# Vision-transformer block on one core: input loads cut into smaller parts in order of use, and the patch tiles opened one half step earlier

## Chip, cores and metric

One core of a Trainium2 chip runs the whole program. The metric is the device time of one execution in microseconds (us), from repeated runs of the same program; lower is better.

## What is computed

The reference embeds 32 images of 3 x 96 x 96 into 38 tokens each (one extra token, one class token, 36 patches) and applies one attention block and one feed-forward block. Cut to what matters:

```python
patches = _patchify(x)                                  # 32 x 36 x 768
proj = einsum('bnk,dk->bnd', patches, W) + b            # 768 -> 256
out = concatenate([cls, proj]) + pos_embedding          # 37 tokens
h = concatenate([cls_tok, out])                         # 38 tokens of 256
h = h + attn(layernorm(h))    # q, k, v through a latent of 64; 16 heads of 16; causal softmax
h = h + ffn(layernorm(h))     # s = x Win + b; relu(s*W1 + b1) summed with W2; times Wout + bout
```

All products are float32.

## The kernel before

The 1216 tokens (32 x 38) lie in ten tiles of up to 128 tokens (TS, TN, lines 40 and 41). The attention works by groups of four images (eight groups, `q`) and by units of two images (sixteen units, `u`); the feed-forward part works by chunks of one or two tiles.

**Tile front end.** For each tile t TensorE (PE) multiplies the pixels by the token weights, six parts of 128 rows each, in `patches` (L736 to L741; two matmul instructions per part, so 12 for a tile and 6 for half of one). GpSimd (POOL) has added the two halves of the token table in `add_table` (L230 to L232). VectorE (DVE) adds both in `add_h` (L550), takes statistics in `stats1` (L556), POOL makes the reciprocal deviation in `rstd_1` (L241, through L234 to L239), DVE normalizes in `normalize1` (L563), PE transposes in `xn_transposes` (L743, L747) and ScalarE (ACT) keeps the result in `keep_xnT` (L397). POOL's `add_bproj` (L247) prepares the residual. The second layer norm has the same shape: `residual2` (L602), `rstd_2`, `normalize2` (L612, L615), `xn2_transposes` (L847), and `result` (L618) adds the last product.

**Attention.** `latents(q)` (L750 to L758) needs the transposed tiles of its group, and `V_kept` of the group before, since the bank is shared; `queries_keys` (L761), `values` (L776, L781), `scores(u)` (L786, L800), `softmax(u)` on DVE (L580 to L590), the exponential on ACT (L420), `p_transposes` (L806), `attend(u)` (L816, L827), `weighted_values(u)` on DVE (L592 to L600: a reciprocal and a product that makes `y`), `y_transposes(u)` (L833, L836), `project` (L840). `spread_v` (L569) on DVE spreads the values of a group into the block form.

**Order.** There is no scheduler: each engine has an order written out by hand, a head part and then `half(u)` for u = 0 to 15, and engines meet only through semaphores. On PE a half step is, in this order: `values(q+1)` (odd u), `y_transposes(u-1)`, `p_transposes(u)`, `queries_keys(q+1)` (even u), a product or transposes of the feed-forward side, `scores(u+1)`, the transposes and the second half of a patch tile, `attend(u)`, the first half of a patch tile, `latents(q+2)` (odd u). In DVE's half step the softmax comes before `normalize2`, then `add_h` and `stats1` of an opened tile, then `weighted_values(u)`. PE works in its order: a wait at `y_transposes` holds everything behind it.

Which tile is opened where stands in one table and is read by PE, ACT and DVE: at the end of step u the first half of `OPENED[u]`, in step u+1 the second half, `add_h` and `stats1`, in step u+2 `normalize1`, transposes and `keep_xnT`. Tiles 0 to 4 are made in the head; tile 5 has its first half in the head and its second in half step 1.

```python
OPENED = {2: 6, 4: 7, 6: 8, 8: 9}
```

**Loads.** Two queues issue the loads: SyncE (SP, L209 to L220) and ACT (L389 to L393). SP issues the pixels of tile 0 in two parts of 192 KB (rows of 1.5 KB), two of six parts of the token weights (256 KB, rows of 2 KB), pixels of tile 1 (384 KB), table of tile 1 (256 KB), then pixels and table of tiles 2, 3, 4, `ffn_w`, and the rest. ACT issues the other four parts of the weights in two loads, table of tile 0, `small` (constants, 106 KB) and `att_w` (448 KB). On PE the first tile is split into three pairs of parts, each behind its own semaphore (L884 to L891).

## Time and profile before

| quantity | us |
|---|---|
| median of 3 runs | 150.4 |
| lowest and highest | 149.42, 150.68 |
| the profiled execution's own time | 150.52 |
| its span, first to last instruction | 148.2 |

The rows further down come from the profiled execution; their times start at the beginning of its span. PE is the matmul part of TensorE and PEld its weight loads. A row of the chain or of the timeline gives start, duration, engine, what is written and the line. "x6" counts instructions. A bracket at the end of a row gives the idle time of the engine before it and what ended it.

### The profile page before, as it was taken

The page shows a single profiled execution, that of the slowest core. Times are in us where ns is not written, and L with a number is a line of the kernel's source. Part 1 is how long each engine was busy: PE and PEld are TensorE (multiplying, and loading weights), DVE is VectorE, ACT ScalarE, POOL GpSimd, SP SyncE. Part 2 cuts the span into 40 slices and gives each one's busy share as a digit, 9 for nine tenths or more (in the row PEclk, how much of TensorE's full clock was granted, in tenths as well). Part 3 has the DMA queues.
Part 4 walks back from the last instruction along what each step waited for, and adds up shares of the span by engine and source line. Part 5 has one row for each costly group of instructions (what it writes and reads, how often), then busy time and mean ns, then how long its engine had stood idle before and what let it go on. Part 6 is the DMA issues. An engine that isn't in the chain of part 4 may idle for free.

```text
span 148.2 us, 3404 instructions
## 1 busy us (share of the span) xinstructions
PE 133.7 (90%) x1346; PEld 100.6 (68%) x1346; DVE 91.7 (62%) x204; ACT 71.9 (49%) x171; POOL 66.7 (45%) x101
## 2 busy tenths in 40 slices
PE   6879999699999999999999999989997698997771
PEld 2458876476777777687778767757774575886760
DVE  3045559747947748586785958397796857626511
ACT  1201132274372477657336533878869485534910
POOL 0035869700425061528604402045699995409800
PEclk9999999999999999999999999999999999999999
DMA  5999996000000000000000010000000102001101
GB/s 121 362 405 406 405 395 257 0 0 4 0 2 4 0 2 4 2 0 4 0 0 4 0 35 4 0 0 4 2 0 4 35 0 97 13 0 38 71 20 33
DMA packets 5255, 10.15 MB, mean 68 GB/s; under 512 B 568, under 2 KB 2168, under 8 KB 5240
## 3 DMA queue, kind: packets, MB, share of 16 engines
q1 hardware_dynamic: 4520, 8.59, 15.4%
q10 hardware_dynamic: 720, 1.35, 2.9%
q8 instruction: 10, 0.16, 0.5%
q14 instruction: 5, 0.04, 0.1%
HBM read 8.69 MB, written 1.25 MB: 67 GB/s over the span
## 4 chain that ended last, share of the span: by engine, by line
PE 63%; POOL 12%; DVE 8%; ACT 7%; DMA 5%; issue 2%; SPq 1%
PE bank L739 15%; PE bank L870 6%; PE bank L827 6%; PE bank L800 5%; DMA x_sb<-in_xT 5%; PE bank L843 5%; POOL hid L260 4%; ACT hid L454 4%; PE bank L765 3%; PE bank L754 3%; POOL hid L266 3%; PE bank L811 3%; PE bank L781 3%; PE bank L836 3%; PE bank L794 2%
## 5 line engine op out<-in xcount | busy, mean ns | idle before, releaser
L739 PE MATMUL bank<-w_tok,x_sb 128*128 128x256 f32 (+2 forms) x120 | 30.2, 391 | 1.5 <-DMA x_sb<-in_xT 0.8
L237 POOL TENSOR_SCALAR ve<-mv 128x1 f32<-128x1 f32 (+2 forms) x20 | 4.4, 222 | 57.2 <-DVE mv L561 36.1
L739 PEld LDWEIGHTS bank<-w_tok,x_sb 128*128 128x128 f32 (+2 forms) x120 | 20.8, 185 | 6.7 <-DMA x_sb<-in_xT 2.2
L422 ACT ACTIVATE P<-P 76x608 f32<-76x608 f32 x16 | 11.4, 710 | 20.7 <-DVE P L587 20.7
L454 ACT ACTIVATE hid<-s,small 128x256 f32<-128x256 f32 (+3 forms) x44 | 20.4, 535 | 0.1
L582 DVE TENSOR_REDUCE smax<-bank 76x16 f32<-76x608 f32 x16 | 12.4, 778 | 11.4 <-PE bank L800 11.4
L827 PEld LDWEIGHTS bank<-Vbd,PT 114*64 114x64 f32 (+3 forms) x384 | 12.4, 125 | 3.8 <-issue 3.7
L827 PE MATMUL bank<-Vbd,PT 114*64 114x51 f32 (+3 forms) x384 | 14.2, 218 | 0.0
L587 DVE TENSOR_TENSOR P<-bank,smax 76x304 f32<-76x304 f32 x32 | 13.6, 465 | 0.6
L566 DVE SCALAR_TENSOR_TENSOR xn<-tok,mv,rstd 128x256 f32<-128x256 f32 (+2 forms) x10 | 10.4, 1035 | 5.7 <-POOL rstd L239 5.7
L574 DVE TENSOR_TENSOR Vbd<-bank,small 114x512 f32<-114x512 f32 x16 | 10.3, 684 | 4.8 <-PE bank L781 4.8
L399 ACT ACTIVATE xnT<-bank 128x256 f32<-128x256 f32 (+2 forms) x10 | 3.8, 375 | 18.7 <-PE bank L747 18.7
L800 PEld LDWEIGHTS bank<-Kz,Qm 64*76 64x76 f32 x256 | 10.0, 144 | 3.7 <-issue 3.7
L800 PE MATMUL bank<-Kz,Qm 64*76 64x76 f32 x256 | 12.3, 235 | 0.0
L232 POOL TENSOR_TENSOR tok<-tok 128x256 f32<-128x256 f32 x10 | 8.1, 814 | 9.1 <-DMA tok<-in_table 9.1
L239 POOL TENSOR_TENSOR rstd<-ve,minus_half 128x1 f32<-128x1 f32 (+2 forms) x20 | 11.4, 568 | 1.7
L843 PE MATMUL bank<-ffn_w,yT 128*128 128x256 f32 (+2 forms) x40 | 11.1, 401 | 0.4 <-ACT yT L432 0.2
L870 PE MATMUL bank<-hid,diag 128*128 128x256 f32 (+3 forms) x64 | 9.8, 303 | 1.5 <-ACT hid L454 1.5
L606 DVE TENSOR_TENSOR tok<-bank,tok 128x256 f32<-128x256 f32 (+2 forms) x10 | 4.2, 423 | 11.0 <-PE bank L843 11.0
L870 PEld LDWEIGHTS bank<-hid,diag 128*128 128x128 f32 x64 | 8.6, 191 | 2.4 <-ACT hid L454 1.2
L260 POOL TENSOR_TENSOR hid<-hid,small 128x1024 f32<-128x1024 f32 (+1 forms) x6 | 10.1, 1688 | 0.1
L615 DVE SCALAR_TENSOR_TENSOR xn<-tok,mv,rstd 128x256 f32<-128x256 f32 (+2 forms) x10 | 8.4, 836 | 2.7 <-POOL rstd L239 2.7
(72 smaller groups left out, 245.7 us busy)
## 6 DMA issues: line engine op xcount, KB each, us to landing
x_sb<-in_xT SPq DMA_DIRECT2D x9, 384.0 KB, 11.0
tok<-in_table SPq DMA_DIRECT2D x9, 256.0 KB, 11.1
out<-tok SPq DMA_DIRECT2D x8, 128.0 KB
ffn_w<-in_ffn_w SPq DMA_DIRECT2D x1, 768.0 KB, 10.5
w_tok<-in_wT ACTq DMA_DIRECT2D x2, 256.0 KB, 4.2
att_w<-in_att_w ACTq DMA_DIRECT2D x1, 448.0 KB, 7.9
x_sb<-in_xT SPq DMA_DIRECT2D x2, 192.0 KB, 4.3
tok<-in_table ACTq DMA_DIRECT2D x1, 256.0 KB, 5.7
```

Source lines behind the costliest of these rows:

```text
L239: pool.tensor_tensor(r[0:n, t:t + 1], ve[0:n, t:t + 1], minus_half[0:n, :], ALU.pow).then_inc(done, 1)
L260: pool.tensor_tensor(hid[:, b, rows, 0:n], hid[:, b, rows, 0:n], fw2[:, rows].unsqueeze(2).to_broadcast([128, 4, n]), ALU.mult).then_inc(w ...
L422: act.activation(P[:, u % 2], P[:, u % 2], ACT.Exp, scale=SCALE).then_inc(exp_done, 1)
L454: last = act.activation(hid[:, i % 2, k, 0:n], s[:, i % 2, 0:n], ACT.Relu, bias=fb1[:, k:k + 1], scale=fw1[:, k:k + 1])
L566: dve.scalar_tensor_tensor(xn[0:n, t, :], tok[0:n, t, 0, :], mv1[0:n, t, 0:1], rstd1[0:n, t:t + 1].to_broadcast([n, D]), ALU.subtract, ALU ...
L582: dve.tensor_reduce(smax[:, u % 2], scores_in(u), AX_X, ALU.max).then_inc(max_done, 1)
L587: dve.tensor_tensor(P[:, u % 2, :, 4 * h:4 * h + 4, :], scores_in(u)[:, h].rearrange("p (b n) k -> p b n k", b=UI), smax[:, u % 2, h, :].r ...
L739: last = mm(tile_in(dst, t), x_sb[:, t, k, 0:n], w_tok[:, k, :], start=(k == 0), stop=(k == KC - 1))
L800: last = mm(dst[:, h, 4 * b + 2 * c:4 * b + 2 * c + 2, :].rearrange("p a k -> p (a k)"), Qm[rows, q % 2, c, i, :, :].rearrange("p a t -> p ...
L827: last = mm(y_in(u)[64 * b:64 * b + wide, hh:hh + n, :].rearrange("p h d -> p (h d)"), PT[0:n * T, u % 2, at:at + wide], Vbd[0:n * T, q % ...
L843: last = mm(tile_in(dst, t), yT[:, c, TS[t]:TS[t] + TN[t]], wproj[:, c, :], start=(c == 0), stop=(c == DC - 1))
L870: last = mm(bank[:, dst, 0:CN[i]], diag[:, k, :], hid[:, i % 2, k, 0:CN[i]], start=(k == 0), stop=(k == KH - 1))
```

## The change

It cuts the six parts of the token weights and the pixels of tile 0 into single loads of 128 KB (rows of 1 KB), deals them to the two queues in turn, cuts the pixels of tile 1 in two, moves the pixels of tile 2 ahead of the table of tile 1, and the table of tile 0 behind `small`. PE waits for each part. Tile 5 is multiplied whole in the head; its `add_h` and `stats1` go into half step 0 and its transposes into half step 1. Tiles 6 to 9 are opened at the end of half steps 1, 3, 5 and 7. POOL's order follows.

```diff
--- before.py
+++ after.py
@@ -41,7 +41,7 @@
 TN = [128] * (NT - 2) + [TOKENS - UT - 128 * (NT - 2), UT]
 CHUNKS = [(0,), (1, 2), (3, 4), (5, 6), (7,), (8,), (9,)]
 CN = [sum(TN[t] for t in c) for c in CHUNKS]
-OPENED = {2: 6, 4: 7, 6: 8, 8: 9}
+OPENED = {1: 6, 3: 7, 5: 8, 7: 9}
 EPS = 1e-5
 SCALE = float(HD) ** -0.5
 WARM = 8
@@ -167,9 +167,9 @@
             return bank[:, 2 * (u % 2), 0:2 * 128].rearrange("p (c n) -> p c n", c=DC)
 
 
-        w_in = [sem("w0_in"), sem("w1_in"), sem("w2_in")]
+        w_in = [sem("w%d_in" % k) for k in range(KC)]
         x_in = [sem("x%d_in" % t) for t in range(NT)]
-        x0b_in = sem("x0b_in")
+        x0b_in, x0c_in, x1b_in = sem("x0b_in"), sem("x0c_in"), sem("x1b_in")
         table_in = [sem("table%d_in" % t) for t in range(NT)]
         small_sem, att_w_sem, ffn_w_sem = sem("small_sem"), sem("att_w_sem"), sem("ffn_w_sem")
         warm_set, psum_set, set_dve, set_pool = sem("warm_set"), sem("psum_set"), sem("set_dve"), sem("set_pool")
@@ -206,12 +206,16 @@
         @blk.sync
         def _(sp):
             h = KC // 2
-            sp.dma_start(x_sb[:, 0, 0:h], xT[0][:, 0:h]).then_inc(x_in[0], 16)
-            sp.dma_start(x_sb[:, 0, h:], xT[0][:, h:]).then_inc(x0b_in, 16)
-            sp.dma_start(w_tok[:, 4:6], wT[:, 4:6]).then_inc(w_in[2], 16)
-            sp.dma_start(x_sb[:, 1], xT[1]).then_inc(x_in[1], 16)
+            sp.dma_start(x_sb[:, 0, 0:2], xT[0][:, 0:2]).then_inc(x_in[0], 16)
+            sp.dma_start(w_tok[:, 1], wT[:, 1]).then_inc(w_in[1], 16)
+            sp.dma_start(w_tok[:, 2], wT[:, 2]).then_inc(w_in[2], 16)
+            sp.dma_start(x_sb[:, 0, 4:6], xT[0][:, 4:6]).then_inc(x0c_in, 16)
+            sp.dma_start(w_tok[:, 5], wT[:, 5]).then_inc(w_in[5], 16)
+            sp.dma_start(x_sb[:, 1, h:], xT[1][:, h:]).then_inc(x1b_in, 16)
+            sp.dma_start(x_sb[:, 2], xT[2]).then_inc(x_in[2], 16)
             sp.dma_start(tok[:, 1], table[1]).then_inc(table_in[1], 16)
-            for t in range(2, 5):
+            sp.dma_start(tok[:, 2], table[2]).then_inc(table_in[2], 16)
+            for t in range(3, 5):
                 sp.dma_start(x_sb[:, t], xT[t]).then_inc(x_in[t], 16)
                 sp.dma_start(tok[:, t], table[t]).then_inc(table_in[t], 16)
             sp.dma_start(ffn_w[:], ffn_w_in).then_inc(ffn_w_sem, 16)
@@ -309,47 +313,45 @@
                                fw2.unsqueeze(2).to_broadcast([128, KH, 128]), ALU.mult).then_inc(set_pool, 1)
             add_bproj(2)
             add_bproj(3)
+            add_table(5)
 
             def half(u):
                 if u == 0:
                     rstd_1(4)
                     add_bproj(4)
-                    add_table(5)
                     add_table(6)
-                if u == 1:
                     rstd_1(5)
                     add_bproj(5)
+                if u == 1:
                     add_table(7)
                 if u == 2:
                     rstd_2(0)
+                    rstd_1(6)
+                    add_bproj(6)
                     pool.wait_ge(set_dve, 4)
                     add_bout(0)
+                if u == 3:
                     add_table(8)
-                if u == 3:
-                    rstd_1(6)
-                    add_bproj(6)
                     add_table(9)
                 if u == 4:
+                    rstd_1(7)
                     rstd_2(1)
+                    add_bproj(7)
                     add_bout(1)
                 if u == 5:
                     weigh(0, 0)
-                    rstd_1(7)
                     weigh(0, 1)
-                    add_bproj(7)
                     fold(0)
                 if u == 6:
                     rstd_2(2)
+                    rstd_1(8)
                     fold_on(0)
                     add_bout(2)
-                if u == 7:
-                    rstd_1(8)
                     add_bproj(8)
                 if u == 8:
                     rstd_2(3)
+                    rstd_1(9)
                     add_bout(3)
-                if u == 9:
-                    rstd_1(9)
                     add_bproj(9)
                 if u == 10:
                     rstd_2(4)
@@ -386,10 +388,13 @@
 
         @blk.scalar
         def _(act):
-            act.dma_start(w_tok[:, 0:2], wT[:, 0:2]).then_inc(w_in[0], 16)
-            act.dma_start(w_tok[:, 2:4], wT[:, 2:4]).then_inc(w_in[1], 16)
+            act.dma_start(w_tok[:, 0], wT[:, 0]).then_inc(w_in[0], 16)
+            act.dma_start(x_sb[:, 0, 2:4], xT[0][:, 2:4]).then_inc(x0b_in, 16)
+            act.dma_start(w_tok[:, 3], wT[:, 3]).then_inc(w_in[3], 16)
+            act.dma_start(w_tok[:, 4], wT[:, 4]).then_inc(w_in[4], 16)
+            act.dma_start(x_sb[:, 1, 0:KC // 2], xT[1][:, 0:KC // 2]).then_inc(x_in[1], 16)
+            act.dma_start(small[:], small_in).then_inc(small_sem, 16)
             act.dma_start(tok[:, 0], table[0]).then_inc(table_in[0], 16)
-            act.dma_start(small[:], small_in).then_inc(small_sem, 16)
             act.dma_start(att_w[:], att_w_in).then_inc(att_w_sem, 16)
             act.wait_ge(set_pool, 1)
             act.activation(warm[:], minus_half[0:1, 0:1], ACT.Exp)
@@ -500,7 +505,7 @@
                     keep_xnT(4, 5)
                 if u == 12:
                     keep_xn2T(5, 4)
-                if u == 2:
+                if u == 1:
                     keep_xnT(5)
                 if u - 2 in OPENED:
                     keep_xnT(OPENED[u - 2])
@@ -662,7 +667,9 @@
                 q = u // 2
                 if u == 0:
                     normalize1(4)
-                if u == 2:
+                    add_h(5)
+                    stats1(5)
+                if u == 1:
                     normalize1(5)
                 if u - 2 in OPENED:
                     normalize1(OPENED[u - 2])
@@ -687,9 +694,6 @@
                     softmax(u + 1)
                 if u in (2, 6, 8):
                     normalize2({2: 0, 6: 2, 8: 3}[u])
-                if u == 1:
-                    add_h(5)
-                    stats1(5)
                 if u - 1 in OPENED:
                     add_h(OPENED[u - 1])
                     stats1(OPENED[u - 1])
@@ -881,16 +885,15 @@
 
 
             first, second = range(0, KC // 2), range(KC // 2, KC)
-            pe.wait_ge(x_in[0], 16)
-            pe.wait_ge(w_in[0], 16)
-            patches(0, range(0, 2), 4)
-            pe.wait_ge(w_in[1], 16)
-            pe.wait_ge(x0b_in, 16)
-            patches(0, range(2, 4), 4)
-            pe.wait_ge(w_in[2], 16)
-            patches(0, range(4, 6), 4)
+            for k in range(KC):
+                if k % 2 == 0:
+                    pe.wait_ge([x_in[0], x0b_in, x0c_in][k // 2], 16)
+                pe.wait_ge(w_in[k], 16)
+                patches(0, range(k, k + 1), 4)
             pe.wait_ge(x_in[1], 16)
-            patches(1, dst=5)
+            patches(1, first, 5)
+            pe.wait_ge(x1b_in, 16)
+            patches(1, second, 5)
             pe.wait_ge(x_in[2], 16)
             patches(2, first, 7)
             pe.wait_ge(small_sem, 16)
@@ -917,7 +920,7 @@
             xn_transposes(3, 5)
             pe.wait_ge(x_in[5], 16)
             pe.wait_ge(xnT_kept, 3)
-            patches(5, first)
+            patches(5)
             pe.wait_ge(V_kept, 1)
             latents(1)
             pe.wait_ge(set_pool, 2)
@@ -971,12 +974,10 @@
                 if u == 0:
                     pe.wait_ge(xnT_kept, 4)
                     xn_transposes(4, 5)
-                if u == 2:
+                if u == 1:
                     xn_transposes(5)
                 if u - 2 in OPENED:
                     xn_transposes(OPENED[u - 2])
-                if u == 1:
-                    patches(5, second)
                 if u - 1 in OPENED:
                     patches(OPENED[u - 1], second)
                 if u == 4:
```

## Rows read from the trace of the kernel before

**Rows 1.** The page: the span and the busy time of each engine.

```profile
span 148.2 us, 3404 instructions
...
PE 133.7 (90%) x1346; PEld 100.6 (68%) x1346; DVE 91.7 (62%) x204; ACT 71.9 (49%) x171; POOL 66.7 (45%) x101
```

**Rows 2.** Windows of 4 us: stretch, length, busy of each engine, granted clock, DMA, GB/s.

```profile
88.00:92.00 4.00, 4.00 (x59) 2.93 (x57) 3.16 (x9) 0.98 (x2) 0.49 (x2) 1.00 0.01 4
...
112.00:116.00 4.00, 1.74 (x22) 1.15 (x20) 2.90 (x5) 3.06 (x7) 3.84 (x6) 1.00 0.12 36
```

**Rows 3.** The chain that ended last, in order of time.

```profile
2.13 7.42 DMA x_sb<-in_xT
...
9.59 4.15 PE bank L739 x18
...
13.75 0.22 PE bank L747 x2
...
26.75 1.21 DVE Vbd L574 x2
...
46.32 1.05 PE bank L781 x8
...
47.70 0.40 PE bank L811 x6
...
48.60 0.70 PE bank L800 x16
...
49.30 1.49 PE bank L739 x6
...
50.80 0.82 PE bank L827 x21
...
52.74 0.34 PE bank L836 x2
...
82.93 0.44 PE bank L880 x2
...
94.82 0.73 PE bank L800 x16
...
95.57 0.80 DVE smax L582
```

**Rows 4.** Windows of 1 us in the loads, columns as in rows 2.

```profile
4.00:5.00 1.00, 0.93 (x3) 0.17 (x2) 0.00 (x0) 0.55 (x2) 0.00 (x0) 1.00 0.96 363
...
10.00:11.00 1.00, 1.00 (x7) 0.87 (x6) 0.18 (x1) 0.00 (x0) 0.31 (x1) 1.00 1.03 407
```

**Rows 5.** DMA issues of the stretch 2.5 to 3.0: KB, us to landing.

```profile
att_w<-in_att_w ACTq DMA_DIRECT2D x1, 448.0 KB, 7.9
...
tok<-in_table SPq DMA_DIRECT2D x1, 256.0 KB, 8.0
```

**Rows 6.** Timeline, 0 to 28: tile 0, then DVE's hold on PE.

```profile
10.69 0.72 POOL L232 TENSOR_TENSOR tok<-tok 128x256 f32<-128x256 f32 x1 [2.53 <-DMA tok<-in_table]
...
12.29 0.94 DVE L566 SCALAR_TENSOR_TENSOR xn<-tok,mv,rstd 128x256 f32<-128x256 f32 x1 [2.09 <-POOL rstd L239]
...
28.00 0.78 PE L754 MATMUL bank<-xnT,att_w 128*128 128x152 f32 x4 [1.25 <-DVE Vbd L574]
```

**Rows 7.** Timeline of DVE, half steps 2, 3 and 8.

```profile
45.30 0.47 DVE L615 SCALAR_TENSOR_TENSOR xn<-tok,mv,rstd 128x256 f32<-128x256 f32 x1
...
49.35 0.79 DVE L582 TENSOR_REDUCE smax<-bank 76x16 f32<-76x608 f32 x1 [0.64 <-PE bank L800]
...
50.94 0.41 DVE L554 TENSOR_TENSOR tok<-bank,tok 128x256 f32<-128x256 f32 x1
...
52.21 0.42 DVE L598 TENSOR_TENSOR y<-bank,rsum 102x256 f32<-102x256 f32 x1
...
53.03 0.94 DVE L566 SCALAR_TENSOR_TENSOR xn<-tok,mv,rstd 128x256 f32<-128x256 f32 x1 [0.40 <-POOL rstd L239]
...
84.62 0.41 DVE L622 TENSOR_TENSOR tok<-bank,tok 128x256 f32<-128x256 f32 x1
```

## The prediction

> **What bounds the kernel now.** I read the page first, then the windows, then the chain in order of time, then the timelines around the few places where PE waits. The page gives a span of 148.2 us with PE busy for 133.7 of it [rows 1]. The profiled execution took 150.52, so 2.3 us lie around the span; it is 0.1 above the median of 150.4, and I add my sum to 150.52. A measurement of this kernel tells about 1% (1.5 us) from no change.
>
> Four stretches have different limits. Until 9.59 the chain is a DMA, the pixels of tile 1 [rows 3], with the DMA engines fully used [rows 4]. From 9.59 PE never waits until about 21; 18 products take 4.15 us and the first transposes start at 13.75 [rows 3]. From 21 to 28 DVE is in the chain, and PE stands idle for 1.25 us before the latents of group 1, until DVE's `spread_v` has ended (26.75 + 1.21) [rows 3, 6]. From there to 95.55, the end of scores(11), PE is nearly the only engine in the chain, and a window such as 88 to 92 has it busy for all 4.00 us [rows 2, 3]. After 95.55 DVE, ACT and POOL carry the end; DVE's reduction starts 0.02 us after those scores [rows 3], so whatever shifts scores(11) shifts the end by as much. The question is therefore: when does scores(11) end?
>
> **Term 1, the loads.** The patch products start no later than before and no longer wait for two parts at once; tile 1 comes earlier too, since x0, the weights and x1 are now the first 1536 KB of all loads, where before 362 KB of table and constants stood among them. The last weights now lie 1258 KB ahead of the table discussed below in its old place, some 3.3 us, so they land near 7.3; with half a microsecond for their product and 4.15 for the eighteen behind it PE can be through tiles 0 and 1 and half of tile 2 near 12.2 instead of 13.75. But then it must transpose tile 0, and that hangs on another load. On POOL `rstd_1(0)` stands behind `add_table(1)`, so behind the table of tile 1. Before, this table landed 8.0 us after its issue, at 10.6; the POOL sum starts at 10.69, `normalize1(0)` at 12.29 and ends at 13.23 [rows 5, 6]: 2.6 us from landing to a transposable tile 0, just in time for PE.
>
> When does that table land now? `att_w`, fifth on ACT's queue, landed with it (7.9 us after an issue within 0.03 us of the other's) [rows 5], so the two queues move in step, load by load. The table is now eighth on SP's queue and `att_w` eighth on ACT's. The same bytes lie ahead of this pair as before (2602 KB with it) and 384 KB more, the pixels of tile 2, which were moved ahead. 384 KB are 393 kB; at 407 GB/s [rows 4] that is 0.97 us. The rate with small rows is unknown: early, with rows of 1.5 and 2 KB, it is 363 GB/s, later, with rows of 2 to 3.5 KB, 407 [rows 4]; 1310 kB in rows of 1 KB cost nothing more if they move at 363, and 0.7 us more if the rate falls again by as much, to some 300. I take 0.2, nearer to the row at hand. Landing: 10.6 + 1.0 + 0.2 = 11.8. Tile 0 is then ready at 14.4, and PE's transposes start at about 14.45 instead of 13.75: +0.7 us (0.4 to 1.3), with PE idle for some 2 us before. The early gain of PE is spent in waiting. The table of tile 0, now seventh, lands near 10, and its sum, `add_h(0)` and `stats1(0)` fit in before 11.8 + 0.7; small room, no further cost. Behind the transposes the work of PE up to 25.3 is the same; the tables and pixels from tile 3 on come after the same bytes as before and are early enough.
>
> The Trainium skill (Perfetto Trace Analysis, DMA Optimizations) says both that splitting lets some transfers start sooner and that DMAs below 2 KB have significant overhead for each. By the first alone term 1 would be no loss in the loads; by the second it would lie at its upper end. The two rates above lean to the second.
>
> **Term 2, tile 5 whole in the head.** Six more products, 1.49 us [rows 3], stand in front of `latents(1)`, where PE idled for 1.25 [rows 6]: latents(1) starts 0.24 later, and the half step that held these products is 1.49 shorter. Net -1.25 us. DVE's `add_h(5)` and `stats1(5)` (1.05 us) move to half step 0, where it has nearly 3 us free; POOL's `add_table(5)` ahead of `rstd_1(4)` costs 0.7 on an engine with room. If DVE's release of the bank came 0.3 earlier or later than PE's arrival, the gain would be between 0.9 and 1.5.
>
> **Term 3, the order on DVE.** The same PE work is now dealt out otherwise: an even half step has the second half of a tile and not transposes and a first half. So between `attend(u)` and `y_transposes(u)` there stood 1.49 of products and 1.05 of `values` in even steps; now only `values`. Counted from the end of scores(u+1): PE needs 1.49 + 0.82 + 1.05 = 3.36 us to reach `y_transposes(u)` [rows 3]. DVE's work of an odd step before (softmax, `add_h`, statistics, then `y`) ends at 52.63, 3.33 after scores ended at 49.30, and PE arrived at 52.74 [rows 3, 7]: 0.1 of room. In even steps 2, 6 and 8 `normalize2` comes in between, 0.47 long and 0.4 in effect [rows 7]: y at 3.73. PE waits 0.4 us in steps 2 and 6. In step 8 a `result` adds 0.35 on DVE [rows 7], a product of 0.44 on PE [rows 3]: wait 0.3. Step 4 has `project(1)` on PE instead, and no wait. In odd steps `normalize1` starts 0.4 behind `y` and lasts 0.94 [rows 7], then `spread_v` with 1.21 delays the softmax. Where a first half of products and latents follow, PE has cover. In step 9 there are no products left: y of step 8 at 4.08 after scores(9), `normalize1(9)` until 5.07, `spread_v` until 6.3; scores(10) end at 4.1 + 0.34 + 0.40 + 0.22 + 0.98 = 6.05 (0.98 being 0.70 and the two mask products of 0.28). The softmax (1.6) and `y` (0.7) end at 8.6, while PE with transposes 0.22, attend 0.82 and latents 1.12 (from 51.62 to 52.74) is there at 8.2: wait 0.4, of which I count 0.3, as the durations are rounded up. Sum: 0.4 + 0.4 + 0.3 + 0.3 = +1.4; a missing wait for `s` at project(1) gives back 0.1: +1.3. Bounds: 0, if DVE's pieces overlap more closely, and 2.6, if `normalize2` takes the 0.94 us of `normalize1`, which begins together with a POOL sum.
>
> **Term 4.** The transposes of tile 9 now stand ahead of scores(11), 0.22 us as the pair in [rows 3]; behind scores(11) they had been hidden: +0.2. Other transposes and products are only moved within the PE-bound stretch. The new semaphore waits are met before they matter, and the POOL order follows DVE's: at 0.
>
> **Sum.** 0.7 - 1.25 + 1.3 + 0.2 = +0.95: 150.52 + 0.95 = 151.5 us, +0.6%. Ends of the terms: 0.4 - 1.5 + 0 + 0.2 = -0.9 and 1.3 - 0.9 + 2.6 + 0.2 = +3.2.
>
> **Rivals.** *A, DVE's order costs nothing* (term 3 is 0): 150.52 - 0.35 = 150.2. For it: 0.4 is a small difference of two sums of ten durations. Against it: the step shown had only 0.1 of room.
>
> *B, tile 0 is ready when PE is.* The table of tile 1 would have to land below 10, so that PE transposes near 12.4: -1.4 in term 1, and with term 3 at 0, 150.52 - 1.4 - 1.25 + 0.2 = 148.1, faster. Against it: 384 KB more lie ahead of it, and the DMA engines were full.
>
> *C, the small rows are slow.* This is the slower side by one mechanism: from a rate of 250 GB/s on, the 1310 kB take 1.6 us more than at 363; the table lands at 13.2, tile 0 is ready at 15.8, term 1 is +2.1, and the time 152.9. It decides against the change from a landing of about 12.3 on (151.5 + 0.5 is 1% above the median).
>
> *D, longer waits on DVE.* Term 3 at its upper end: 150.52 - 0.35 + 2.6 = 152.8.
>
> *E, the clock falls in the new gap.* The granted clock is 1.00 in all windows [rows 2], also where PE idles 2.26 of 4 us, though in two pieces; no row has one gap of 2 us. The eighteen products and transposes after it (some 4 us by the chain's 4.15 for 18) would at half clock take up to 4 us more, some of it hidden in later waits; I price it at 2: 153.5. The Trainium skill (TensorE: Matmul & The Clock Gate, Loop structure matters more than you think) warns of long DMA waits between matmuls for this reason.
>
> **Chances.** Forecast 0.46 (own range 150.8 to 152.3; 0.38 within 1%, 0.08 slower), A 0.17 (0.14 within, 0.03 faster), B 0.09, C 0.12, D 0.12, E 0.04. So faster 0.12, within 1% 0.52, slower 0.36. The range from 149.4 to 153.0 leaves out B, E and the outer parts of A, C and D, about 2 in 10.
>
> **What would show it.** In the profile of the changed kernel: the table of tile 1 lands near 11.8; PE is idle for about 2 us ahead of its first L747, which starts near 14.4 and not 13.75; no wait on DVE ahead of latents(1), which start near 28.9; waits of PE at L836 for `y` of 0.3 to 0.4 after steps 2, 6, 8 and 9, none after 4; scores(11) ends near 96.5. The table landing before 10.5, or PE busy without a gap at its first transposes, makes term 1 wrong; no waits at L836 make term 3 wrong; a wait of PE for DVE ahead of latents(1) makes term 2 wrong.

## The result and the profile after

The changed kernel takes 152.66 us (median of four runs, 152.33 to 155.73) beside 150.09 for the one before: ratio 1.0165, 95% interval 1.0103 to 1.0227, so slower by 1.0 to 2.3%. A second set of the same kernel (e12) gave 1.0215 (1.0119 to 1.0311). The forecast was 151.5, within 149.4 to 153.0. Spans are compared below between executions with a granted clock of 0.995 or more ("the clock up"); the ratios leave out executions more than 1.5% above the fastest of their kernel, and so keep some with a lower clock.

Of the profiled execution, 152.52 us with a span of 150.6, the page begins so, in answer to [rows 1]:

```profile
span 150.6 us, 3410 instructions
...
PE 133.8 (89%) x1346; PEld 102.5 (68%) x1346; DVE 89.9 (60%) x204; ACT 71.7 (48%) x171; POOL 66.9 (44%) x101
...
PEclk9999699999999999999999999999999999999999
```

PE has the same busy time as before, and a span longer by 2.4 us. The first transposes start 1.25 later, and a slower clock behind them adds the rest: of the 40 slices the fifth shows a granted clock of 0.6, where before's was never under 0.9.

Tile 0 and the first transposes in the timeline, in answer to [rows 6]:

```profile
6.35 6.05 PE L743 MATMUL bank<-w_tok,x_sb 128*128 128x256 f32 x26 [0.87 <-DMA w_tok<-in_wT]
...
10.12 0.73 POOL L236 TENSOR_TENSOR tok<-tok 128x256 f32<-128x256 f32 x1 [9.31 <-DMA tok<-in_table]
...
12.14 0.72 POOL L236 TENSOR_TENSOR tok<-tok 128x256 f32<-128x256 f32 x1 [1.29 <-DMA tok<-in_table]
...
13.75 0.94 DVE L571 SCALAR_TENSOR_TENSOR xn<-tok,mv,rstd 128x256 f32<-128x256 f32 x1 [1.68 <-POOL rstd L243]
...
14.83 0.66 PE L751 MATMUL bank<-small,xn 128*128 128x128 f32 x2 [2.43 <-DVE xn L571]
```

PE is through tiles 0 and 1 and half of tile 2 at 12.4, then stands for 2.43 us: POOL's second sum waits for the table of tile 1 until 12.1 (the forecast: 11.8), `rstd_1(0)` is queued behind it, and `normalize1(0)` ends at 14.7. The transposes start at 14.83, where before had 13.75 in the chain and 13.58 in the timeline.

The windows around the gap (columns as in rows 2):

```profile
13.00:14.00 1.00, 0.00 (x0) 0.00 (x0) 0.25 (x1) 0.00 (x0) 0.92 (x3) 1.00 1.04 397
14.00:15.00 1.00, 0.17 (x1) 0.20 (x2) 1.00 (x2) 0.00 (x0) 0.41 (x1) 0.79 1.10 423
15.00:16.00 1.00, 1.00 (x4) 0.91 (x4) 0.63 (x3) 0.38 (x1) 0.21 (x1) 0.50 1.01 406
16.00:17.00 1.00, 1.00 (x4) 0.73 (x4) 0.30 (x1) 0.00 (x0) 0.92 (x4) 0.50 0.97 393
17.00:18.00 1.00, 1.00 (x4) 0.82 (x3) 0.19 (x1) 0.00 (x0) 0.77 (x2) 0.50 1.04 405
18.00:20.00 2.00, 2.00 (x12) 1.75 (x11) 1.03 (x3) 0.36 (x1) 0.63 (x2) 1.00 1.04 395
```

Behind the idle time PE worked at 0.50 of full clock, 1.2 instead of 2.4 GHz, for some 3 us: four matmuls a microsecond instead of six. Three other executions of this kernel in the same set had granted clocks of 1.000, 1.000 and 0.964. The two with 1.000 took 152.33 and 152.79 us, on either side of the 152.52 of this one, so the fall is seen in the span and not in the time.

The chain, in answer to [rows 3]:

```profile
4.06 8.01 DMA tok<-in_table
12.14 0.72 POOL tok L236
12.87 0.20 POOL ve L241
13.14 0.58 POOL rstd L243
13.75 0.95 DVE xn L571
14.83 0.66 PE bank L751 x2
15.50 3.89 PE bank L743 x12
...
28.29 2.59 PE bank L743 x12
30.88 0.52 PE bank L758 x4
...
97.22 0.72 PE bank L804 x16
97.97 0.80 DVE smax L587
```

The load in the chain is no longer the pixels of tile 1 but its table. Twelve products take 3.89 us behind the gap and 2.59 at full clock later. No wait for DVE stands ahead of latents(1) at 30.88 (30.72 in the timeline). Scores(11) end at 97.9 instead of 95.5.

The waits of PE between 28 and 100 (in total, times, longest):

```profile
PE bank L840 <- DVE y L603: 1.8, 6, 0.4
PE bank L847 <- ACT s L447: 0.2, 1, 0.2
```

and where the longer ones lie, in the timeline of PE:

```profile
50.21 0.40 PE L840 MATMUL bank<-small,y 102*128 102x102 f32 x2 [0.43 <-DVE y L603]
...
63.25 0.40 PE L840 MATMUL bank<-small,y 102*128 102x102 f32 x2 [0.16 <-DVE y L603]
...
76.64 0.39 PE L840 MATMUL bank<-small,y 102*128 102x102 f32 x2 [0.44 <-DVE y L603]
...
90.00 0.39 PE L840 MATMUL bank<-small,y 102*128 102x102 f32 x2 [0.39 <-DVE y L603]
94.39 0.39 PE L840 MATMUL bank<-small,y 102*128 102x102 f32 x2 [0.17 <-DVE y L603]
```

These are the transposes of y of steps 2, 4, 6, 8 and 9, in which before's trace has no wait.

### The profile page after: what moved, and what is told of

The parts are those of the page before. It is cut to its first block, busy times and chain, and to the rows that moved or that the text cites. A ratio compares the mean times of both kernels' runs of the same rounds, so it can differ in the third digit from the quotient of the medians.

```text
span 150.6 us, 3410 instructions
## 1 busy us (share of the span) xinstructions
PE 133.8 (89%) x1346; PEld 102.5 (68%) x1346; DVE 89.9 (60%) x204; ACT 71.7 (48%) x171; POOL 66.9 (44%) x101
## 3 DMA queue, kind: packets, MB, share of 16 engines
HBM read 8.69 MB, written 1.25 MB: 66 GB/s over the span
## 4 chain that ended last, share of the span: by engine, by line
PE 49%; DVE 19%; POOL 13%; DMA 5%; ACT 5%; issue 4%; SPq 2%
PE bank L743 11%; PE bank L874 6%; DMA tok<-in_table 5%; PE bank L847 4%; POOL hid L264 4%; PE bank L804 4%; DVE smax L587 4%; ACT hid L459 3%; DVE P L592 3%; PE bank L769 3%; PE bank L831 3%; POOL hid L270 3%; PE bank L815 2%; PE bank L840 2%; PE bank L758 2%
## 5 line engine op out<-in xcount | busy, mean ns | idle before, releaser
L743 PE MATMUL bank<-w_tok,x_sb 128*128 128x256 f32 (+2 forms) x120 | 30.8, 401 | 0.9 <-DMA w_tok<-in_wT 0.9
L743 PEld LDWEIGHTS bank<-w_tok,x_sb 128*128 128x128 f32 (+2 forms) x120 | 22.1, 194 | 5.8 <-issue 1.8
L587 DVE TENSOR_REDUCE smax<-bank 76x16 f32<-76x608 f32 x16 | 12.4, 775 | 11.5 <-PE bank L804 11.5
L831 PEld LDWEIGHTS bank<-Vbd,PT 114*64 114x64 f32 (+3 forms) x384 | 12.4, 125 | 3.5 <-issue 3.4
L243 POOL TENSOR_TENSOR rstd<-ve,minus_half 128x1 f32<-128x1 f32 (+2 forms) x20 | 11.8, 589 | 1.7
L236 POOL TENSOR_TENSOR tok<-tok 128x256 f32<-128x256 f32 x10 | 7.5, 759 | 10.6 <-DMA tok<-in_table 10.6
L571 DVE SCALAR_TENSOR_TENSOR xn<-tok,mv,rstd 128x256 f32<-128x256 f32 (+2 forms) x10 | 8.7, 872 | 4.5 <-POOL rstd L243 4.4
L620 DVE SCALAR_TENSOR_TENSOR xn<-tok,mv,rstd 128x256 f32<-128x256 f32 (+2 forms) x10 | 8.8, 884 | 2.7 <-POOL rstd L243 2.7
```

The source lines that it names most:

```text
L243: pool.tensor_tensor(r[0:n, t:t + 1], ve[0:n, t:t + 1], minus_half[0:n, :], ALU.pow).then_inc(done, 1)
L587: dve.tensor_reduce(smax[:, u % 2], scores_in(u), AX_X, ALU.max).then_inc(max_done, 1)
L743: last = mm(tile_in(dst, t), x_sb[:, t, k, 0:n], w_tok[:, k, :], start=(k == 0), stop=(k == KC - 1))
L831: last = mm(y_in(u)[64 * b:64 * b + wide, hh:hh + n, :].rearrange("p h d -> p (h d)"), PT[0:n * T, u % 2, at:at + wide], Vbd[0:n * T, q % ...
```

## The experiments

The ratios are to the kernel before, run on the same chip. Three times are read from each trace: the start of the first transposes in the timeline, the end of scores(11), and the span.

| kernel | transposes | scores(11) end | between | span |
|---|---|---|---|---|
| before | 13.58 | 95.52 | 81.9 | 148.2 |
| changed | 14.83 | 97.92 | 83.1 | 150.6 |
| e1 | 14.14 | 99.07 | 84.9 | 154.4 |
| e2 | 13.69 | 95.62 | 81.9 | 148.3 |
| e3 | 15.03 | 96.95 | 81.9 | 149.6 |
| e4 | 14.63 | 96.56 | 81.9 | 149.3 |
| e5 | 12.68 | 93.79 | 81.1 | 149.1 |
| e6 | 13.83 | 95.94 | 82.1 | 148.6 |
| e7 | 14.25 | 96.17 | 81.9 | 151.5 |
| e8 | 13.66 | 94.83 | 81.2 | 147.5 |
| e9 | 12.66 | 94.60 | 81.9 | 147.3 |
| e10 | 13.09 | 94.69 | 81.6 | 147.4 |
| e11 | 13.39 | 94.97 | 81.6 | 147.6 |
| e12 | 15.06 | 98.28 | 83.2 | 153.4 |

In all rows but e1, e5, e7 and e12, whose clock fell near 120, the span is the end of scores(11) plus 52.6 to 52.7, as the prediction assumed. With 81.9 between, a span is the start of the transposes plus 134.6, so a span alone tells roughly how late the head was. It does so to some 0.4 us only, as "between" varies with no edit at all: it is 81.9 and 81.6 in two traces of the kernel before. The difference is PE's wait ahead of latents(1), 1.25 us in one [rows 6] and 0.89 in the other (e11):

```profile
27.46 0.79 PE L754 MATMUL bank<-xnT,att_w 128*128 128x152 f32 x4 [0.89 <-DVE Vbd L574]
```

From the start of latents(1) to the end of scores(11) both take 67.5.

**e1: the loads alone.** The new SP and ACT issues, the semaphores and PE's wait for each part; tile 5, half steps and POOL as before. The lines below are its edit against the changed kernel.

```diff
-OPENED = {1: 6, 3: 7, 5: 8, 7: 9}
+OPENED = {2: 6, 4: 7, 6: 8, 8: 9}
...
-            patches(5)
+            patches(5, first)
```

Expected: 

> The loads and the per-part waits of the change alone, with tile 5, the half steps and POOL as before. Theory (the table of tile 1 landing late holds PE at its first transposes): PE is through the first half of tile 2 near 12.4 and idles until 14.8, the transposes start 1.1 us later than before's 13.75, scores(11) end 1.1 later; 151.2 us, and up to 1.7 more in an execution whose granted clock falls in the gap. Rival (the early progress of PE is kept, the whole loss is in the half steps): 150.1 or less. A third, that DVE's chain before latents(1) shifts less than PE's: the gain or loss there under 0.5, time 150.6.

Measured: 152.66 and 152.81 in the two executions with a clock of 1.000 and 0.989; ratio 1.0203 (1.0129 to 1.0277). The loads alone cost as much as the whole change. The rivals (the early progress is kept; a gain or loss under 0.5) have fallen. The size is above the 151.2 of the theory. The profiled execution is another one, of 156.17 us:

```profile
11.41 0.72 POOL L236 TENSOR_TENSOR tok<-tok 128x256 f32<-128x256 f32 x1 [0.56 <-DMA tok<-in_table]
...
14.14 0.41 PE L754 MATMUL bank<-small,xn 128*128 128x128 f32 x2 [1.87 <-DVE xn L573]
```

Its clock fell elsewhere, in 28 to 40 and near 120, not behind this gap.

**e2: the order alone.** The changed kernel with the loads and first waits of before.

```diff
-            for k in range(KC):
-                if k % 2 == 0:
-                    pe.wait_ge([x_in[0], x0b_in, x0c_in][k // 2], 16)
-                pe.wait_ge(w_in[k], 16)
-                patches(0, range(k, k + 1), 4)
+            pe.wait_ge(x_in[0], 16)
+            pe.wait_ge(w_in[0], 16)
+            patches(0, range(0, 2), 4)
```

Expected: 

> The change without its loads: tile 5 whole in the head, tiles opened at the end of odd half steps, POOL's order of the change, loads and first waits as before. Theory (terms 2 to 4): latents(1) start near 28.2, waits of PE for y of 0.4 after steps 2, 6, 8, shorter ones elsewhere, together 1.3; -1.25 + 1.3 + 0.2 = +0.2: 150.3 us, clock 1.00 throughout. Rival (the half steps carry the whole loss): 151.8 or more. Rival (the half steps gain, the loads lose it all): 149.0.

Measured: ratio 0.9987 (0.9949 to 1.0026); spans 147.1 in the median of eight executions with the clock up, as before's 147.1. The transposes-to-scores time is 81.9, before's. The trace has the waits that term 3 named:

```profile
PE bank L833 <- DVE y L596: 2.0, 7, 0.4
```

Two of the seven, 0.4 us together, stand in before's trace too. So tile 5 in the head and the new waits on DVE cancel in the trace. The whole loss lies in the loads.

**e3: the gap filled.** The changed kernel with ten products on a free bank ahead of the first transposes.

```diff
+            for _ in range(10):
+                mm(bank[:, 6, :], warm_in[:, 0:128], warm_in[:], start=True, stop=True)
             pe.wait_ge(small_sem, 16)
             xn_transposes(0, 4)
```

Expected: 

> The changed kernel with ten bf16 products of 128x512 (0.22 us each, 2.2 in all) on a free bank, in PE's gap ahead of the first transposes; nothing else waits for them. Theory (the idle gap of 2.4 us lets the clock fall, and the fall costs 1.7 us of span beside the wait itself): transposes still start near 14.8, the granted clock stays at 1.00, twelve products behind them take 2.6 instead of 3.9 us, span 148.9, time about 151.3. Rival (the fall has nothing to do with the gap): the clock still falls to 0.50 in some execution and the time stays at 152.5.

Measured: 151.59, 151.64, 153.61 and 153.68; ratio 1.0196 (1.0091 to 1.0301). In the trace the wait ahead of the transposes shrinks to 0.2, the clock stays at 1.00, and the time to scores(11) is 81.9 instead of 83.1: the fall in the profiled execution of the changed kernel had cost 1.2 us, not 1.7. The expected span of 148.9 is missed, as the transposes start at 15.03 and not at 14.8. Nor is the kernel faster, as the changed kernel's own executions with the clock up (spans 149.3, 149.6 and 149.9) are where e3's are (149.6 and 149.7). The late start is the loss; the fall comes on top in some executions. Whether the filling prevents it can't be told from four executions.

```profile
PE bank L751 <- DVE xn L571: 0.2, 1, 0.2
```

**e4: rstd_1(0) first on POOL**, in the changed kernel.

```diff
             add_table(0)
-            add_table(1)
             rstd_1(0)
+            add_table(1)
```

Expected: 

> The changed kernel with POOL's rstd_1(0) ahead of add_table(1), so that tile 0 no longer waits for the table of tile 1. Theory: statistics of tile 0 end at 12.06, normalize1(0) runs from 13.1 to 14.0, the transposes start near 14.1 instead of 14.8 and the gap of PE shrinks from 2.4 to 1.6; 0.7 us less than the changed kernel, and the 1.7 of the clock gone as well if the shorter gap keeps it up: 150.9 to 152.0. Rival (the table of tile 0, landing at 10.1, is the real limit, and what follows is held by tile 1's sum anyway): no gain over 0.3.

Measured: ratio 1.0147 (1.0066 to 1.0228), spans 149.1 and 149.3 with the clock up: 0.5 less than the changed kernel. The transposes start at 14.63, where 14.1 was expected, since the table of tile 0 came later in this execution:

```profile
10.61 0.72 POOL L236 TENSOR_TENSOR tok<-tok 128x256 f32<-128x256 f32 x1 [9.79 <-DMA tok<-in_table]
...
14.63 0.41 PE L751 MATMUL bank<-small,xn 128*128 128x128 f32 x2 [2.22 <-DVE xn L571]
```

Freed from the table of tile 1, tile 0 hangs on its own: POOL's `rstd_1(0)` now waits for the statistics. There are two gates. In the traces of the changed kernel, e1, e3 and e12 the statistics of tile 0 end 0.1 to 0.9 us ahead of POOL's sum for tile 1. The gain, 0.5 in spans of two executions, lies between the theory's 0.7 and the rival's 0.3, and the intervals of the ratios overlap, so the size is not settled. The clock did not fall behind this gap of 2.22.

**e5: tile 5 whole in the head, nothing else**, in the kernel before.

```diff
-            patches(5, first)
+            patches(5)
...
-                if u == 1:
-                    patches(5, second)
```

Expected: 

> The kernel before with one edit: the second half of tile 5's product moved from half step 1 into the head, in front of latents(1). Theory (term 2): it fills PE's idle 1.25 us there; latents(1) start 0.24 later, no new wait at y_transposes; 1.2 us less than before: 148.7. Rival (that stretch is bound by DVE further on, at the first y, and the freed time in step 1 is waited away): within 0.3 of before.

Measured: ratio 0.996 (0.9904 to 1.0016); spans 146.6 against 147.1. From transposes to scores(11) it gains 0.8, not 1.25: in step 1 nothing but `latents` is left between `attend` and the transposes of y, and PE waits:

```profile
38.38 0.39 PE L836 MATMUL bank<-small,y 102*128 102x102 f32 x2 [0.82 <-DVE y L598]
```

From latents(1) to the end of scores(11) it takes 66.8 against 67.5: the 1.49 of moved products less this wait of 0.82. So the gain in the head is real and partly waited away. Theory and rival each hold in part, and the ratio is not clear of no change. In the full change the first half of tile 6 stands in that place and covers it.

**e6: only the pixels of tile 2 ahead of the table of tile 1**, with the large loads of before.

```diff
-            sp.dma_start(tok[:, 1], table[1]).then_inc(table_in[1], 16)
-            for t in range(2, 5):
+            sp.dma_start(x_sb[:, 2], xT[2]).then_inc(x_in[2], 16)
+            sp.dma_start(tok[:, 1], table[1]).then_inc(table_in[1], 16)
+            sp.dma_start(tok[:, 2], table[2]).then_inc(table_in[2], 16)
+            for t in range(3, 5):
```

Expected: 

> The kernel before with one edit: the pixels of tile 2 issued ahead of the table of tile 1, in the large loads of before. Theory (the place of the table in the queue carries term 1): the table lands 1.0 later, near 11.6, the first transposes start near 14.3 to 14.7, the time is 0.6 to 1.0 above before. Rival (the small rows carry it): within 0.3 of before.

Measured: ratio 1.0133 (1.0021 to 1.0245); spans 148.6 and 149.1 with the clock up, 1.5 to 2.0 above before's 147.1. The trace has PE waiting for DVE at the transposes, which before's did not:

```profile
11.13 0.73 POOL L234 TENSOR_TENSOR tok<-tok 128x256 f32<-128x256 f32 x1 [3.35 <-DMA tok<-in_table]
...
13.83 0.41 PE L749 MATMUL bank<-small,xn 128*128 128x128 f32 x2 [0.87 <-DVE xn L568]
```

The trace shows a smaller shift than expected (the sum at 11.13 for 11.6, the transposes at 13.83 for 14.3 to 14.7), the spans a larger one (1.5 to 2.0 for 0.6 to 1.0). By the ratios, 1.0133 of 1.0165 to 1.0215, one swapped pair of loads, with no row cut, makes more than half of the loss; the interval goes down to 0.2%, so the share is rough. The rival (the rows carry it all) has fallen, if narrowly.

**e7: the changed kernel with that pair back.**

```diff
-            sp.dma_start(x_sb[:, 2], xT[2]).then_inc(x_in[2], 16)
             sp.dma_start(tok[:, 1], table[1]).then_inc(table_in[1], 16)
+            sp.dma_start(x_sb[:, 2], xT[2]).then_inc(x_in[2], 16)
```

Expected: 

> The changed kernel with one edit: the table of tile 1 issued ahead of the pixels of tile 2. Theory: the table lands 0.5 to 1.0 earlier, near 11.2, but PE now needs the pixels of tile 2 near 11 and gets them near 11.5; the transposes start near 13.8 instead of 14.8 and the time falls by 0.9 from the changed kernel, more where the clock no longer falls. Rival (the small rows, or the table of tile 0 behind small, carry the loss): under 0.3 less.

Measured: 150.47 (span 148.5) in the one execution with the clock up, 1.1 less than the changed kernel's 149.6 (the middle one of 149.3, 149.6 and 149.9); three others lie at 153.5 to 153.8 with a clock of 0.975. One execution is no interval, so this is inconclusive on size. The trace, of one of the slower-clocked executions (151.5, the fall near 120), shows new waits:

```profile
PE bank L743 <- DMA w_tok<-in_wT: 1.5, 1, 1.5
PE bank L743 <- DMA x_sb<-in_xT: 1.0, 1, 1.0
```

PE now waits for a part of the weights and for the pixels of tile 2, and both table sums come together at 10.22.

**e8: normalize2 behind weighted_values**, on e2.

```diff
-                if u in (2, 6, 8):
-                    normalize2({2: 0, 6: 2, 8: 3}[u])
...
                 weighted_values(u)
+                if u in (2, 6, 8):
+                    normalize2({2: 0, 6: 2, 8: 3}[u])
```

Expected: 

> The half steps and tile 5 of the change with the loads of before (as e2), and on DVE normalize2 of steps 2, 6 and 8 behind weighted_values instead of ahead of add_h. Theory (term 3): y is made 0.4 earlier in these steps, before PE arrives; the waits of 0.4 at y_transposes vanish in steps 2, 6 and 8 and normalize2 fits into DVE's idle 0.4 behind y; 1.0 less than e2, 148.7. Rival (the waits move to another place, softmax of the next step coming later): within 0.3 of e2.

Measured: ratio 0.9995 (0.995 to 1.0041), against 0.9987 for e2: no gain in time. The trace has none of the waits of steps 2, 6 and 8, so the mechanism is as stated, but less comes of it than the 1.0 expected. From transposes to scores(11) it takes 81.2 instead of 81.9. Of this 0.3 lies ahead of latents(1), where the edit does nothing and two traces of before differ by as much; from latents(1) on it takes 66.9 instead of 67.3. The other part of the 1.26 us of lost waits comes back: PE waits 0.58 for `y` in step 9 instead of 0.17, and 0.26 for a `normalize2` that is now late. Spans fall by 0.3 (146.8 against 147.1), which agrees with 0.4. The rival (within 0.3 of e2) was right in size.

**e9: tile 0 freed.** The changed kernel with the table of tile 0 ahead of `small`, DVE's three copies out of `small` behind `stats1(0)`, and POOL as in e4.

```diff
+            act.dma_start(tok[:, 0], table[0]).then_inc(table_in[0], 16)
             act.dma_start(small[:], small_in).then_inc(small_sem, 16)
-            act.dma_start(tok[:, 0], table[0]).then_inc(table_in[0], 16)
...
-            dve.wait_ge(small_sem, 16)
...
             stats1(0)
+            dve.wait_ge(small_sem, 16)
```

Expected: 

> The changed kernel, its loads cut as they are, with tile 0 freed from late loads: the table of tile 0 issued ahead of small, DVE's three copies out of small behind stats1(0), and POOL's rstd_1(0) ahead of add_table(1). Theory (tile 0 has two gates, the table of tile 1 and its own table behind small and beside the pixels of tile 2; both must go): its own table lands near 8.8, tile 0 is ready near 12.2, PE reaches it near 12.3 and does not idle; span near 147.0, 2.6 less than the changed kernel at full clock, level with before. Rival (the cut loads cost by their small rows as such): the transposes start after 13.5 with PE waiting for pixels or weights, and the time stays 1% above before.

Measured: ratio 1.0063 (1.0019 to 1.0106): some two thirds of the loss are gone, but it is not level with before. The profiled execution does what the theory says:

```profile
8.93 0.72 POOL L236 TENSOR_TENSOR tok<-tok 128x256 f32<-128x256 f32 x1 [8.11 <-DMA tok<-in_table]
...
12.66 0.41 PE L751 MATMUL bank<-small,xn 128*128 128x128 f32 x2
```

Its span of 147.3 is the lowest of twelve, however; the median of eight with the clock up is 148.65, so, by "transposes plus 134.6", their heads are some 1.3 us later than the one seen, their transposes near 14, which is what the rival expected. Which wait that is, no trace shows; e7's waits for cut weights and pixels are one candidate. Theory and rival both hold in part.

**e10: e9 with e8's edit.**

```diff
                 weighted_values(u)
+                if u in (2, 6, 8):
+                    normalize2({2: 0, 6: 2, 8: 3}[u])
```

Expected: 

> The kernel of e9 with normalize2 of steps 2, 6 and 8 behind weighted_values, as in e8. Theory: from the first transposes to the end of scores(11) 0.7 less than in e9; span near 146.4, 0.4% under before. Rival: as e8 showed no gain over e2 in time, within 0.2% of e9.

Measured: ratio 1.0021 (0.9959 to 1.0084); spans 147.4 to 148.0. In the trace 81.6 instead of e9's 81.9 lies between transposes and scores(11), 0.3 less where 0.7 was expected, as in e8 from latents(1) on. The ratio is 0.4% under e9's with overlapping intervals, so theory and rival are not told apart. Neither this nor any other version beats the kernel before clearly; e5 has the lowest ratio, with an interval that still holds 1.

**e11: the kernel before once more.**

Expected: 

> The kernel before, profiled once more. Theory (the first profile had a head 1.1 us later than most executions, which have spans near 147.1 at full clock): the table of tile 1 lands near 9.8, the first transposes start near 12.6, from them to the end of scores(11) again 81.9. Rival (the head is the same and the difference lies elsewhere): transposes near 13.6.

Measured: 150.3, span 147.6 with a clock of 0.996. The table of tile 1 is summed from 10.25, the transposes start at 13.39: between the two expectations, nearer to the rival's. The other executions of before with the clock up have spans of 147.05, 147.1 and 147.2 in the medians of three sets (6, 13 and 12 executions). By "transposes plus 134.6" (134.3 with the 81.6 of this trace) their transposes start near 12.5 to 12.8, as e5's do at 12.68 with the same loads. That is worked out, not seen in a trace of before.

**e12: the changed kernel once more.**

Expected: 

> The changed kernel once more, beside e9 and e10. Theory: span near 149.7 at full clock, 1.2 more where the clock falls in the gap; the table of tile 1 lands near 12.1 and the transposes start near 14.9, with little spread, since a load and not PE's arrival sets them. Rival: a head that varies as that of before does.

Measured: ratio 1.0215 (1.0119 to 1.0311). The only execution with the clock up has a span of 149.3. The profiled one is another, with a span of 153.4 and a clock of 0.963. The granted clock fell behind the gap here too, and once more near 120:

```profile
15.06 0.41 PE L751 MATMUL bank<-small,xn 128*128 128x128 f32 x2 [2.43 <-DVE xn L571]
...
16.00:17.00 1.00, 1.00 (x4) 0.80 (x3) 0.08 (x1) 0.00 (x0) 0.91 (x3) 0.50 0.98 396
```

The second row is a window of 1 us, columns as in rows 2. The "little spread" that was expected is not there: in the four traces with the loads of the change the transposes start at 14.14 (e1), 14.83, 15.03 (e3) and 15.06, so the head varies nearly as much as before's.

## Why the prediction was right, and where it was not

**Direction and place.** The forecast said slower by 0.95 us, through a late table of tile 1. The kernel is slower, and for that reason: e1 and e2 put the whole loss on the loads, and the chain runs through the table, `add_table(1)`, `rstd_1(0)` and `normalize1(0)`.

The size is not right: 0.6% was within what a measurement tells, and that case had the largest chance (0.52); 1.65% is outside it. The measured 152.66 lies outside the forecast's own range (150.8 to 152.3) and nearer to the prices of rivals D (152.8) and C (152.9), neither of which came about as described; that the total came near them is chance.

**Term 1 was mis-sized.** It was +0.7 (0.4 to 1.3). Between the two profiled executions it is 1.25 (13.58 to 14.83), with the table landing at 12.1 for 11.8. Between executions with the clock up it is about 2.5: the changed kernel has spans of 149.3 to 149.9, before's are 147.1 in the median, and the half steps give nothing (e2). That all of it lies ahead of the transposes is worked out from spans, not seen in a trace of before.

First, the base was wrong: one profiled execution was taken for the kernel, and its span was 1.1 us longer than most (148.2 against 147.1). Before's transposes start when PE is through its products: in no trace with before's order of loads does PE wait for DVE there, and the last eighteen follow the pixels of tile 1. These were there at 9.59 in this execution and at 8.24 in e5, with the same loads.

Second, the table of tile 1. POOL sums it from 9.82 to 10.88, 10.46 in the mean, in five traces with before's order of loads (before, e2, e5, e8, e11), and from 11.41 to 12.37, 12.07 in the mean, in four with the changed one (changed, e1, e3, e12). That is 1.6 later, where the forecast had 1.2: 1.0 for the pixels of tile 2 and 0.2 for the cut loads. The window from 3 to 7 us, columns as in rows 2, of the kernel before in e11:

```profile
3.00:7.00 4.00, 4.00 (x11) 2.16 (x10) 0.00 (x0) 1.49 (x2) 0.12 (x1) 1.00 1.05 393
```

and of the changed kernel:

```profile
3.00:7.00 4.00, 3.13 (x12) 1.81 (x11) 0.00 (x0) 1.49 (x2) 0.00 (x0) 1.00 0.95 299
```

Six traces with the large loads have 359 to 400 GB/s there, eight with the cut ones 283 to 340, in the means 384 and 310. Over the whole first 8 us the cut ones are 0.24 MB behind (they move a little more in the first 3), or 0.6 us at 407 GB/s. So the cut loads cost about 0.6 where I took 0.2, and this with the 1.0 for the pixels makes the 1.6; e6's trace, with the pixels alone, shows 0.7 of it. (The 1310 kB of the prediction are a slip: nine loads of 128 KB are 1180 kB.) Rival C, slow small rows, was thus half true: its mechanism is there, its rate of 250 and its landing of 13.2 are not.

**Term 2** was -1.25, made of -1.49 and +0.24. The first holds: behind latents(1) e5 gains 0.7, which is 1.49 less a wait of 0.82 for y of step 1. This follow-up wait was not in the sum, though the full change covers it. The second lies within what traces of one kernel differ by: latents(1) start 14.62 (e2) and 14.30 (e5, e8) behind the transposes, against 14.42 and 14.07 in the two traces of before.

**Term 3** was +1.3, with waits of 0.4, 0.4, 0.3 and 0.3 in steps 2, 6, 8 and 9 and none in 4. Measured in the changed kernel: 0.43, 0.44, 0.39, 0.17, and 0.16 in step 4. The sum, 1.6, is 0.2 above the 1.4; rival A (no waits) and D (twice the waits) have both fallen.

**Term 4** was +0.2, and no run measures it alone. Terms 2 to 4 together were +0.25; e2 has 0.0 for them from the transposes to scores(11), and nothing in time.

**Rival E**, the clock, had 0.04 and happened in the profiled execution. It costs 1.2 to 1.3 us of span in the two traces of the changed kernel that show it ("between" of 83.1 and 83.2 for 81.9), not 2. Both have it at a gap of 2.43 us; that of e1 shows none behind 1.87, and e4's none behind 2.22. That the gap is the cause is argued from this and not shown: of the 59 other executions of before, eight have granted clocks of 0.984 to 0.992, and where theirs fell no trace shows. The Trainium skill (TensorE: Matmul & The Clock Gate, Loop structure matters more than you think) warns that PE goes cold when a long DMA wait stands between matmuls. The two traces with a gap of 2.43 us agree with it. Rival B, tile 0 ready as early as PE, is what e9 built by other edits, and only its fastest execution showed it.

## What to carry to other kernels

A load that comes early helps only if what the engine does next hangs on nothing later: follow the in-order queue of each engine to the load at its end (here POOL's sum of a table that tile 0 does not need) before reordering loads. A profiled execution is one sample; where several executions list their spans, compare the profiled one with them before taking its head as the base of a sum of half microseconds. Work moved out of a step takes its cover with it, so look at the next wait in that step. Splitting a load so that its rows get shorter has a price of its own, here some 0.6 us over the first 8.

## What was not expected of the hardware

The cut loads, in rows of 1 KB, moved 283 to 340 GB/s in 3 to 7 us, against 359 to 400 for rows of 1.5 and 2 KB. The DMA view speaks mostly for the rows. A row is a packet there, beside some small ones. From 3 to 5 us of the kernel before (packets, bytes, rate, then for each of the two queues packets, MB and share of the 16 engines' time):

```profile
DMA packets 456, 0.72 MB, mean 361 GB/s; under 512 B 55, under 2 KB 251, under 8 KB 456
q10 hardware_dynamic: 234, 0.42, 58.4%
q1 hardware_dynamic: 222, 0.30, 40.5%
```

and of the changed kernel:

```profile
DMA packets 598, 0.55 MB, mean 275 GB/s; under 512 B 63, under 2 KB 598, under 8 KB 598
q10 hardware_dynamic: 299, 0.27, 46.4%
q1 hardware_dynamic: 299, 0.28, 45.1%
```

The shares add up to 99% and 92%, which is less than a third of the fall from 361 to 275 GB/s. The rest lies in the packets: one takes 69 ns for 1.6 KB before and 49 ns for 0.9 KB after (32 us, which is 16 engines for 2 us, times the shares, divided by the packets), so a shorter row takes less time, but not in proportion. No run changed the rows alone.

The Trainium skill (Perfetto Trace Analysis, DMA Optimizations) states a significant overhead for DMAs under 2 KB. This agrees if a row is meant by it, as the cut loads themselves are of 128 KB and more. The Trainium skill (DMA: Bandwidth & Descriptors, Specifications) puts the smallest transfer for line rate at 512 bytes. Rows of 1 KB stayed below the rate of longer ones here, and the measurement decides.

Executions of one program differ in the head: with before's order of loads, traces have the first transposes at 12.68 (e5), 13.39 (e11), 13.58 (before), 13.66 (e8) and 13.69 (e2). The landing of loads varies by that much, and nothing in the head's program up to there does.

`normalize1(0)` on DVE and `add_table(2)` on POOL begin within 0.1 us of each other in most traces, and then one of the two is slow: DVE's takes 0.94 us in the kernel before and in the changed one, where POOL's sum takes 0.72; in e11 DVE's takes 0.48 and POOL's 1.02. In the changed kernel this lies on the chain, and e9, whose DVE took 0.49, was spared it.
